# Four PSUM banks for score maxima and one shared ring of three for everything else, in an attention and mixture-of-experts kernel

### What is the reference?

```python
q, k, v = (einsum('btc,hcd->bhtd', xs, W) for W in (Wq, Wk, Wv))
att = softmax(q @ k.T / 4, axis=-1)                  # 8 heads, 1024 x 1024 each
x = x + reshape(att @ v) @ Wproj + bproj
gates = softmax(layernorm(t) @ w_gating)             # 16 experts, the best two are taken
output = sum over the two experts of gate * relu(t @ w1[e]) @ w2[e]
```

### What was edited?

One bank moves from the other products to the maxima: `ps_max` has four banks (`MRING`), and three (`FRONT`) are shared by scores and all other products. `front_order` lists these in TensorE's order, each takes the next of the three banks in that order, and waits until the product that had the bank before has been emptied (`take_front`). ScalarE's copies are put in the same order, right after the exponential of the unit at which TensorE issues the product. The logits are computed in 32 products of 32 token columns instead of 8 of 128; ScalarE copies them out (`copy_logits`, new) and VectorE scales them in SBUF; the three operations of the gate are spread over slots 38, 39 and 40, and its exponential goes from unit 41 to 42. The values' projections move from units 51 and 54 to 60 and 68. In the last image the late products use bank 4, as before.

```diff
-RING = 3
+FRONT, MRING = 3, 4
...
+XT_AT, QK_AT, V_AT = (1, 5), (33, 41, 44, 48), (60, 68)
+OUT_AT, TOK_AT, LOGITS_AT, COUNT_AT, ROWS_AT = (13, 17), (20, 22), 36, 77, (74, 82)
+GATE_AT, CHOOSE_AT = 38, 44
...
+def front_order():
+    yield from (("xt", 0, 0), ("xt", 0, 1), ("wg", 0, 0))
+    yield from (("qk", 0, i) for i in range(4))
+    yield from (("v", 0, 0), ("v", 0, 1), ("m", 0, 0))
+    for b in range(B):
+        for u in range(SLOTS):
+            yield "score", b, u
+            if b < B - 1:
+                yield from (("xt", b + 1, i) for i, at in enumerate(XT_AT) if at == u)
...
+FRONT_BANK = {what: n % FRONT for n, what in enumerate(front_order())}
...
-        ps_score, ps_max = banks[:, 0:RING], banks[:, RING:2 * RING]
-        ps_pv, misc = banks[:, 6], banks[:, 7]
+        ps_max, ps_pv = banks[:, FRONT:FRONT + MRING], banks[:, FRONT + MRING]
...
+            def take(bank, sem_, value):
+                if freed[bank] is not None:
+                    wait(pe, *freed[bank])
+                freed[bank] = (sem_, value)
...
-                wait(pe, max_taken, SLOTS * b + ring_free(m))
+                wait(pe, max_taken, SLOTS * b + m - MRING + 1)
...
-                wait(pe, exp_done, SLOTS * b + ring_free(u))
+                to = take_front("score", b, u, exp_done, SLOTS * b + u + 1)
...
             def logits(b):
-                misc_free(lg_taken, b + 1)
+                to = take_front("logits", b, 0, lg_taken, b + 1)
                 for j in range(TB):
-                    last = nc.tensor.matmul(misc_of(b)[:, j * E:(j + 1) * E], x1[:, j * P:(j + 1) * P], wg_c[:, :],
-                                            start=True, stop=True)
+                    for q in range(0, P, 32):
+                        last = nc.tensor.matmul(to[q:q + 32, j * E:(j + 1) * E], x1[:, j * P + q:j * P + q + 32],
+                                                wg_c[:, :], start=True, stop=True, skip_group_check=True)
...
+            def copy_logits(b):
+                wait(act, lg_psum, b + 1)
+                wait(act, route_a, ROUTE_A * b)
+                nc.scalar.activation(gat[:, :, :], front("logits", b)[:, 0:TB * E].rearrange("p (j e) -> p j e", j=TB),
+                                     ACT.Copy).then_inc(lg_taken, 1)
...
-                        if u == 38:
-                            choose(b - 1)
+                        if u == GATE_AT:
+                            gate = choose(b - 1)
+                        if GATE_AT <= u < GATE_AT + 3:
+                            next(gate)
...
-                    if u % UNITS == MSLOT + 1 and not (last and u > 96):
+                    if u % UNITS == MSLOT and not (last and u > 96):
                         copy_m(b, u // UNITS + 1)
```

More of the change, by code:

```diff
@@ L93, in wait_apart @@
         eng.sem_inc(passed, 1)
-def ring_free(n):
-    return n - RING + 1 if n % SLOTS >= SLOTS % RING else n - SLOTS % RING + 1
+XT_AT, QK_AT, V_AT = (1, 5), (33, 41, 44, 48), (60, 68)
+OUT_AT, TOK_AT, LOGITS_AT, COUNT_AT, ROWS_AT = (13, 17), (20, 22), 36, 77, (74, 82)
+GATE_AT, CHOOSE_AT = 38, 44
+assert SLOTS % MRING == 0
+def front_order():
[7 more added lines that the diff above has]
+                yield from (("xt", b + 1, i) for i, at in enumerate(XT_AT) if at == u)
+                yield from (("qk", b + 1, i) for i, at in enumerate(QK_AT) if at == u)
+                yield from (("v", b + 1, i) for i, at in enumerate(V_AT) if at == u)
+            if b > 0:
+                yield from (("out", b - 1, i) for i, at in enumerate(OUT_AT) if at == u)
+                yield from (("tok", b - 1, i) for i, at in enumerate(TOK_AT) if at == u)
+                if u == LOGITS_AT:
+                    yield "logits", b - 1, 0
+                if u == COUNT_AT:
+                    yield "counts", b - 1, 0
+            if u % UNITS == MSLOT and not (b == B - 1 and u > 96):
+                yield ("m", b, u // UNITS + 1) if u // UNITS + 1 < STAGES else ("m", b + 1, 0)
+LATE = ("out", "tok", "logits", "counts")
+FRONT_BANK = {what: n % FRONT for n, what in enumerate(front_order())}
 def norms_before(b, s):
@@ L232, in metaformer, with front @@
         banks = ctx.enter_context(nc.psum_tensor("banks", [P, 8, HALF], FP32))
-        ps_score, ps_max = banks[:, 0:RING], banks[:, RING:2 * RING]
-        ps_pv, misc = banks[:, 6], banks[:, 7]
-        def misc_of(b):
-            return banks[:, 4] if b == B - 1 else misc
+        ps_max, ps_pv = banks[:, FRONT:FRONT + MRING], banks[:, FRONT + MRING]
+        def front(what, b, i=0):
+            return banks[:, 4] if b == B - 1 and what in LATE else banks[:, FRONT_BANK[what, b, i]]
         ps_h, ps_xt = banks[:, 0:2], banks[:, 6:8]
@@ L1416, in last_image @@
                 if i == 20:
-                    choose(B - 1)
+                    for _ in choose(B - 1):
+                        pass
                 if 24 <= i < 48:
@@ L1451, in _, with take_front @@
         def _(pe):
-            freed = [None]
-            def misc_free(sem_, value):
-                if freed[0] is not None:
-                    pe.wait_ge(*freed[0])
-                freed[0] = (sem_, value)
+            freed = [None] * 8
+            def take(bank, sem_, value):
+                if freed[bank] is not None:
+                    wait(pe, *freed[bank])
+                freed[bank] = (sem_, value)
+            def take_front(what, b, i, sem_, value):
+                take(4 if b == B - 1 and what in LATE else FRONT_BANK[what, b, i], sem_, value)
+                return front(what, b, i)
             def transpose_x(b, half):
-                misc_free(xt_copied, 2 * b + half + 1)
+                to = take_front("xt", b, half, xt_copied, 2 * b + half + 1)
                 wait(pe, x_loaded, 16 * (b + 1))
                 for j in range(4):
-                    last = nc.tensor.transpose(misc[:, j * P:(j + 1) * P],
+                    last = nc.tensor.transpose(to[:, j * P:(j + 1) * P],
                                                x_in[:, (4 * half + j) * P:(4 * half + j + 1) * P], ident[:, :])
@@ L1688, in transpose_y @@
                     last.then_inc(yt_psum, 1)
-            pe.wait_ge(m_copied, STAGES * B)
+            for bank in range(FRONT):
+                wait(pe, *freed[bank])
             transpose_block(0, 0)
```

163 lines of the change are left out of this document (73 added, 90 removed).

### What does the profiler show before the change?

How to read it: one execution, slowest core, us unless ns; L and a number is a source line. 1 busy time by engine, 2 the same in 40 slices (tenths; PEclk the granted TensorE clock), 3 DMA queues, 4 the chain that set the end, 5 groups by cost and what they waited for, 6 DMA issues and landing times. The chain is left out here.

```text
span 2326.0 us, 48689 instructions
## 1 busy us (share of the span) xinstructions
PE 2117.5 (91%) x14610; PEld 1160.1 (50%) x14610; DVE 1840.5 (79%) x4370; ACT 1544.5 (66%) x3153; POOL 1046.1 (45%) x1650
## 2 busy tenths in 40 slices
PE   6989999998999999999989999999888999999996
PEld 3333333333333333333333333333328999999996
DVE  6899989899899989899898999999954544445564
ACT  1677777777776777767676767777664666556553
POOL 3203444443434444444534445444344577645442
PEclk9999999999999999999999999999998999999997
DMA  4222223231323233231323332232233222222576
GB/s 123 47 41 57 57 56 69 42 71 35 68 47 65 49 67 61 49 74 35 68 39 64 55 63 58 56 59 43 61 118 112 72 71 82 89 65 70 155 241 184
DMA packets 135676, 170.79 MB, mean 73 GB/s; under 512 B 31568, under 2 KB 101592, under 8 KB 135414
## 3 DMA queue, kind: packets, MB, share of 16 engines
q1 hardware_dynamic: 118582, 134.25, 26.7%
q0 software_dynamic: 16896, 34.12, 4.2%
HBM read 64.86 MB, written 48.87 MB: 49 GB/s over the span
## 5 line engine op out<-in xcount | busy, mean ns | idle before, releaser
L978 DVE TENSOR_REDUCE sb_m_red<-banks 128x1 f32<-128x512 f32 x2048 | 1326.4, 678 | 154.6 <-PE banks L1491 153.1
L818 ACT ACTIVATE sb_arena_a<-banks 128x512 f32<-128x512 f32 x2048 | 1114.7, 599 | 444.3 <-PE banks L1515 421.2
L1491 PE MATMUL banks<-sb_arena_b 62*128 62x512 f32 x2048 | 815.2, 468 | 104.6 <-DVE sb_m_red L978 91.8
L1515 PE MATMUL banks<-sb_arena_b 64*128 64x512 f32 x2048 | 807.6, 463 | 7.1 <-ACT sb_arena_a L818 7.0
L1491 PEld LDWEIGHTS banks<-sb_arena_b 62*128 62x128 f32 x2048 | 347.6, 188 | 770.7 <-DVE sb_m_red L978 658.1
L1532 PE MATMUL banks<-sb_arena_a,sb_arena_d 128*32 128x512 f32 x4096 | 552.2, 611 | 6.5 <-ACT sb_arena_a L818 0.7
L747 POOL DMA_INDIRECT sorted_rows<-sb_rows,sb_place x256 | 251.4, 982 | 349.0 <-PE banks L1515 318.1
L791 POOL DMA_INDIRECT expert_out<-sb_arena_d x272 | 272.0, 1000 | 240.1 <-DVE sb_arena_d L1368 178.1
L1515 PEld LDWEIGHTS banks<-sb_arena_b 64*128 64x128 f32 x2048 | 338.4, 186 | 28.4 <-ACT sb_arena_a L818 28.0
L1657 PE MATMUL banks<-sb_arena_d,sb_arena_c 128*128 128x128 f32 x2176 | 290.8, 277 | 0.5 <-DVE sb_arena_c L1358 0.5
L1666 PE MATMUL banks<-sb_arena_c 128*128 128x128 f32 x2176 | 288.3, 276 | 0.0
(11 more groups left out here) (166 smaller groups left out, 1620.1 us busy)
## 6 DMA issues: line engine op xcount, KB each, us to landing
sb_arena_b<-sb_arena_c SPq DMA_DIRECT2D x768, 64.0 KB, 2.3
sb_arena_d<-sorted_rows SPq DMA_DIRECT2D x272, 66.0 KB
sb_x_in<-in_x_dram SPq DMA_DIRECT2D x16, 512.0 KB, 3.5
sb_res<-in_x_dram SPq DMA_DIRECT2D x16, 512.0 KB, 3.2
sb_x_all<-sb_res SPq DMA_DIRECT2D x16, 512.0 KB, 3.1
expert_out<-sb_arena_d POOLq DMA_INDIRECT x272
sorted_rows<-sb_rows,sb_place POOLq DMA_INDIRECT x256
sb_arena_a<-in_L_ffn_w_dram SPq DMA_DIRECT2D x4, 1024.0 KB, 7.1
```

Of the source, the lines that this page charges most:

```text
L818: nc.scalar.activation(probs[:, u % PRING, :], ps_score[:, u % RING, :], ACT.Exp, scale=SCALE).then_inc(exp_done, 1)
L978: nc.vector.tensor_reduce(out=m_red[:, s % 2, at:at + 1], in_=ps_max[:, m % SLOTS % RING, :], axis=AX.X, op=ALU.max).then_inc(max_taken, 1)
L1491: nc.tensor.matmul(ps_max[:, m % SLOTS % RING, :], qs[rows_of, g, l, half * HALF + t * P:half * HALF + (t + 1) * P], ks[rows_of, g, l, kh ...
L1515: nc.tensor.matmul(ps_score[:, u % RING, :], ks[rows_of, g, l, i * P:(i + 1) * P], qs[rows_of, g, l, half * HALF:(half + 1) * HALF], start ...
```

### How fast was the old version?

| | us |
|---|---|
| median of three runs | 2324.8 |
| the profiled execution, first to last instruction | 2326.0 |
| TensorE, matmuls busy | 2117.5 (91%) |
| VectorE busy | 1840.5 (79%) |
| ScalarE busy | 1544.5 (66%) |
| GpSimd busy | 1046.1 (45%) |
| a middle batch (batch 5, from exponential 0 to the next batch's) | 104.89 |

### Did it help?

Faster: a run takes 3.0% less time than it did.

The changed kernel takes 2255.1 us (median of 4 runs, 2253.14 to 2256.22) against 2325.62 (4 runs): a ratio of 0.9695, 95% interval 0.9681 to 0.9709. It is 3% faster: 22 us above the forecast of 2233 and inside its range of 2170 to 2300. The profiled execution spans 2254.4 us, 71.6 less than before.

A forecast was written before the change was run, and what follows sets the result against it. VectorE and TensorE, both near full, wait for each other in turn. Terms sum to -6.25 us per middle batch, -87.5 for fourteen, -5.4 for first and last: 2326.0 - 93 = 2233 us, range 2170 to 2300.

The forecast's parts named there:

- a fourth bank that gives slack and not a faster quiet group: Max products: four units without other products go only from 2.70 to 2.64 us, but pairs are ready 1.2 early, not 0.6.
- the wait passing to the score bank: Quiet stretches: the fourth score, not the max product, waits for ScalarE to empty a bank, until 1.22 us after the first pair.
- VectorE did not saturate: Rival, chance 0.15: score banks come free sooner than 1.22 us, VectorE's idle time goes whole, 2156 us.
- The ring did not cost more than it gave: Rival, chance 0.08: eighteen other products a batch in the shared banks each delay scores by 0.49 us, giving 2362 us.
- the tiles did not run one after another: Rival, chance 0.04: the logits as 32-column tiles take 7.7 us and starve VectorE for 6.5, about 2322 us.
- VectorE's own work was taken as its busy time in the earlier trace rows: Pricing of batch 5 by stretch: VectorE's work in each was set to its busy time before the change.
- the ledger: The prediction's sum of gains and losses over the stretches of a middle batch: -6.25 us, to 98.6.
- The logits: Near units 36 and 37: 64 tiled passes take 1.3 us, 1.14 hidden, so 0.16 of VectorE's 0.65 gap stays.
- The gate: After the logits: three operations taking 1.06 us together add 0.2 each when spread over three slots, 0.6 in all.
- Units 107 to 126: Stretch of 13.67 us, VectorE busy 12.64: TensorE's 1.2 lead from the division at 100 to 103 lasts to unit 123, -1.05.
- The counts: At unit 77, stretch of 3.45 us, VectorE busy 2.52: they start later, but the fourth bank's slack returns more, -0.3.
- The values' cover at 60 and 68: Moved values' new stretch: TensorE needs 12.0 us against VectorE's 12.54, cover 0.5; if gone, that comes back.

### Why was the prediction right, and where it was off?

**Right in kind.** Both engines waiting in turn, a fourth bank that gives slack and not a faster quiet group, the wait passing to the score bank: the runs bear each out (quiet groups of 2.71, 2.64 and 2.43 us with the max ring, the score ring and VectorE as the limit; the forecast was 2.70, 2.64 and 2.40). VectorE did not saturate, since the fourth score of a quiet group does stand until 1.21 after its first pair, where 1.22 was forecast. The ring did not cost more than it gave, and the tiles did not run one after another.

**The step that failed: VectorE's own work was taken as its busy time in the earlier trace rows.** That time holds the operations' lengths of before, beside what GpSimd ran then. The prediction did see that place_v would come later, and gave the counts as its next deadline. Its "some 2 us later" was even right: against the start of the division's multiply, add_bias ends 1.98 later than it did (0.71 ahead before, 620.13 - 618.86 = 1.27 behind now). But it did not go on to what stands behind place_v on GpSimd, add_bias, nor ask which VectorE operations read SBUF then. It cost 1.24 us a batch at the division, shown by moving add_bias alone. At the split the collision costs about 0.9 in eleven of fourteen batches, shown by the three in which VectorE's multiply keeps its length; a shorter one stood there before (0.61 of stretching a batch against 1.45). Moving the choice away takes 0.96 from 40 to 51, but the time does not follow, since other stretches take more. A middle batch fell by 4.23 (104.93 without half clock to 100.70), and with the 1.95 of additional stretching it would be 6.18 where the ledger has 6.25. That the two are so near is in part errors that cancel: the terms of the next paragraph are off in both directions.

**Terms that were mis-sized.** The logits: 1.3 taken, 0.67 measured, and the whole gap went. By the Trainium skill, page "TensorEngine Tiling (Array Packing)", section "Instruction Overhead", it would be an estimated 1.6 with the passes one after another; the trace does not agree. That section's advice against tiling a small dimension did not bear on this case either: what is split is the 128 token columns. The gate: 0.46 taken, 0.1 to 0.2 measured; its operations spread out mostly pushed work from one stretch into another. For both together the sum has 1.4, while what is written out for them makes 0.95 (0.65 less 0.16, and 1.06 less 0.6); that the stretch 35 to 40 gave 1.31 is luck, from a gap that went whole and an operation that moved behind the cut. Units 107 to 126: 1.05 taken, 0.54 found. The counts: 0.3 taken, 0.65 found. The values' cover at 60 and 68 was small, as said, but what used it up was VectorE and not TensorE: with add_bias late the stretch takes 12.30, under the 12.54 before.

**The rest of the sum.** 2254.4 is 21.4 over the forecast of 2233: middle batches 21.0 (66.5 saved, 87.5 forecast), the last batch 4.3 (it took 1.6 more instead of 2.7 less; the profile has two falls to half clock in it, and the run with the gate together, with none, took 94.2 there against 98.0), the expert part 0.4; less 0.9 in the first batch and 3.5 ahead of it, which the forecast did not look at and no run explains. The middle batches also gained 7.4 us from half clock that is gone, which was not forecast: by that luck the time is nearer to 2233 than the ledger earned.

**Open.** Why the clock falls in seven of fourteen batches with the same instructions (values back, add_bias late) is not settled: TensorE idles 1.33 us at units 67 to 69 in batch 5, where it does not fall, and 1.35 in batch 8, where it does.

### What carries over to other kernels?

When a change moves a product, follow the queue behind each instruction that now starts later, and for each instruction there ask what the other engines read at that time: an instruction of 0.16 us became one of 1.81. Such a wait shows as a longer instruction and in no list of waits, so compare an operation's time with its own shortest. When a later change moves other work, look again where a long GpSimd operation lands: add_bias met the division at 70, a routing operation at 66 and the division at 102 in three of these kernels. A stall of one engine can cost the other its clock, so a small wait may be paid twice.

### What did the runs show of the hardware?

- A VectorE operation with two SBUF inputs that started clearly inside add_bias or a split ended 0.03 to 0.3 us after it, whatever its own length (0.16, 0.28 or 0.41 alone; 1.81, 1.37 and 1.55 here). Maxima read from PSUM kept their 0.63 to 0.68.
- Which of the two pays was decided within some tens of ns: in the changed kernel VectorE's multiply kept its 0.28 when it started 4, 22 or 23 ns after the split (which then took 1.42 to 1.44), and took 1.37 when it started 49 ns after it (the split 1.28). With the values back it paid at 23 ns too (1.40).
- 64 passes of 32-column tiles with 16 columns each took 0.67 us, 10 ns a pass; eight full-width ones with the same result took 1.96 in 16 records.
- With the values back and add_bias beside the routing, TensorE idled for 2.7 us about units 66 to 69 (batch 5) and its granted clock fell from 1.00 to 0.50, in each of the fourteen batches; batches with a fall took 0.8 to 1.6 us more on average than those without in the seven kernels that had several of both (1.23 in the kernel before, 0.83 with the choice later, 1.61 with three banks for maxima).
